# Expert rows returned by adding scatters into two sums per token, in a top-4 mixture-of-experts kernel

**Profiler page.** How to read it: one execution, slowest core, us unless ns; L and a number is a source line. 1 busy time by engine, 2 the same in 40 slices (tenths; PEclk the granted TensorE clock), 3 DMA queues, 4 the chain that set the end, 5 groups by cost and what they waited for, 6 DMA issues and landing times.

```text
span 1092.5 us, 19916 instructions
## 1 busy us (share of the span) xinstructions
PE 937.5 (86%) x4896; PEld 709.9 (65%) x4897; DVE 634.6 (58%) x2281; ACT 399.6 (37%) x984; POOL 392.8 (36%) x442
## 2 busy tenths in 40 slices
PE   2689999899999998999999986999999999999600
PEld 1568787687776776777777765666666666666400
DVE  7565564524434335687888886755555555555456
ACT  4133322213222234554657642453333333333200
POOL 6700000000000001165655666565566666665500
PEclk9899989989999999796989995799999999999855
DMA  9200199999999609111111121232222222222297
GB/s 268 61 6 7 32 270 227 226 220 222 219 217 218 135 12 225 50 48 42 56 45 49 55 67 62 78 96 73 76 76 78 78 76 72 80 76 73 76 280 204
DMA packets 110320, 123.68 MB, mean 113 GB/s; under 512 B 11773, under 2 KB 100649, under 8 KB 109675
## 3 DMA queue, kind: packets, MB, share of 16 engines
q1 hardware_dynamic: 92526, 92.88, 37.7%
q0 software_dynamic: 13824, 27.21, 7.6%
q10 hardware_dynamic: 3904, 2.78, 1.0%
HBM read 45.79 MB, written 76.15 MB: 112 GB/s over the span
## 4 chain that ended last, share of the span: by engine, by line
PE 68%; DVE 15%; issue 6%; DMA 5%; ACT 3%; POOL 2%; ACTq 0%; DVEq 0%; SPq 0%; POOLq 0%
PE wide L1338 15%; PE bank L1357 7%; PE wide L1134 7%; PE bank L1152 6%; PE wide L1005 4%; DMA out<-inner 3%; PE wide L1285 3%; PE bank L1347 3%; PE bank L1329 2%; PE bank L1011 2%; PE wide L1263 2%; PE bank L1143 2%; PE bank L1247 2%; PE bank L1055 1%; PE bank L1068 1%
## 5 line engine op out<-in xcount | busy, mean ns | idle before, releaser
L1338 PE MATMUL wide<-early,inner 97*128 (+1 forms) x512 | 193.3, 500 | 5.5 <-issue 5.1
L495 POOL TENSOR_TENSOR inner<-inner 113x384 f32<-113x384 f32 x16 | 16.0, 997 | 405.9 <-DVE inner L1914 405.8
L513 POOL DMA_INDIRECT slots<-rows,slot_s x128 | 125.7, 982 | 66.7 <-issue 34.2
L545 POOL DMA_INDIRECT ycomb<-inner,dest x116 | 116.8, 1007 | 54.4 <-issue 49.4
L1338 PEld LDWEIGHTS wide<-early,inner 97*128 97x128 f32 (+1 forms) x512 | 90.0, 192 | 53.0 <-issue 15.8
L1357 PE MATMUL bank<-early,inner 97*128 (+1 forms) x512 | 108.5, 334 | 0.7 <-DVE inner L2047 0.7
L798 ACT COPY inner<-bank 96x256 f32<-96x256 f32 x128 | 47.1, 368 | 148.8 <-PE bank L1329 148.7
L1134 PE MATMUL wide<-rows,xT 97*113 (+1 forms) x256 | 96.9, 502 | 1.9 <-issue 1.9
L2032 DVE COPY inner<-inner 128x1 f32<-128x1 f32 x116 | 17.9, 154 | 126.4 <-PE wide L1338 95.0
L556 POOL TENSOR_TENSOR inner<-inner 128x192 f32<-128x192 f32 x116 | 67.5, 581 | 64.2 <-ACT inner L805 35.7
L1357 PEld LDWEIGHTS bank<-early,inner 97*128 97x128 f32 (+1 forms) x512 | 80.9, 191 | 5.4 <-issue 2.2
(11 more groups left out here) (306 smaller groups left out, 1870.8 us busy)
## 6 DMA issues: line engine op xcount, KB each, us to landing
slots<-early SPq DMA_DIRECT2D x116, 388.0 KB, 10.9
inner<-slots SPq DMA_DIRECT2D x128, 97.0 KB
inner<-ycomb SPq DMA_DIRECT2D x16, 672.0 KB
early<-in_m SPq DMA_DIRECT2D x1, 4608.0 KB
rows<-in_x SPq DMA_DIRECT2D x4, 864.0 KB, 7.5
rows<-in_f SPq DMA_DIRECT2D x2, 1728.0 KB
out<-inner ACTq DMA_DIRECT2D x16, 168.0 KB
early<-in_m SPq DMA_DIRECT2D x1, 2304.0 KB
```

The source lines that it names most:

```text
L513: G.indirect_dma_start(out=slots_d, out_offset=bass.IndirectOffsetOnAxis(ap=slot_s[:, t, k:k + 1], axis=0), in_=rowbuf[:, slot, k, :], in_ ...
L545: G.indirect_dma_start(out=ycomb_d, out_offset=bass.IndirectOffsetOnAxis(ap=dest[:, slot, :], axis=0), in_=ys[:, slot % 2, :], in_offset=N ...
L1338: ins = pe.matmul(up[slot % 2][:, 0:2 * I1], xTm[0:nrow, slot % 2, k, :], m1[0:nrow, bass.ds(e, 1), k, :], start=(k == 0), stop=(k == 1))
```

**Starting point.**

- median of 3 runs: 1095.13 us (1093.82 to 1096.78)
- profiled execution: 1094.75 us, span 1092.5 us
- busy in the span: PE, DVE, ACT, POOL: 937.5, 634.6, 399.6, 392.8 us
- mean granted clock of TensorE: 0.913 of full speed
- loop of 116 blocks: first to last scatter issue: 734.0 to 1032.0 us
- reads of `ycomb`, first to last issue: 1034.4 to 1079.0 us
- DMAs that fill `slots`: 116 of 388 KB, 8 of 194 KB, 4 of 97 KB
- GB/s moved in the slices of the fill, about 164 to 355 us: 217 to 227
- first load of the experts' weights issued: 408.2 us
- GpSimd's first operation of the router stage: 416.9 us
- reads of `ycomb`: 16 of 672 KB and 16 of 6 KB
- stores of the output: 16 of 168 KB and 16 of 1.5 KB

**Task.**

```python
def _L1_ffn_ref(x, scale, gate_w, gate_b, w1, b1, w2, b2):
    E, K, I = (16, 4, 192)
    xf = x.astype(jnp.float32)
    t = xf * jax.lax.rsqrt(jnp.mean(xf * xf, axis=-1, keepdims=True) + EPS) * scale
    t = t.reshape(-1, Hx)
    g = t @ gate_w.T + gate_b
    vals, idx = jax.lax.top_k(g, K)
    w = jax.nn.softmax(vals, axis=-1) / K
    full_w = jnp.zeros((T, E), jnp.float32).at[jnp.arange(T)[:, None], idx].set(w)
    h = jnp.einsum('th,ehf->tef', t, w1) + b1
    h = _swiglu(h)                 # x_glu * sigmoid(1.702 * x_glu) * (x_lin + 1), clipped
    y = jnp.einsum('tei,eih->teh', h, w2) + b2
    out = jnp.einsum('teh,te->th', y, full_w) * K
    return x + out.astype(x.dtype).reshape(Bx, Sx, Hx)
```

**Patch.**

`ycomb` holds two rows per token in place of four. A block's scatter no longer overwrites its destination rows but adds to them (`compute_op=ALU.add`); blocks of even number go to a token's first row, odd ones to its second. A scatter waits until the previous one of the same parity has landed. `ycomb` must start from zeros, so SyncE's queue writes it in full behind the fill of `slots`, with 6 more DMAs: 11,904 rows of 768 bytes, 9.1 MB. In the loop the product of the activation moves from GpSimd to VectorE, the weighing from VectorE to ScalarE, and there are four result buffers in place of two. The last stage reads two rows per token and adds once before `h`. The list of semaphores loses `fin_b` and is left out of the diff.

```diff
--- before.py
+++ after.py
@@ -50,10 +50,12 @@
 LOTS = ((0, 8), (8, 14), (14, 24), (24, 32))
 QUART = B // 4
 HALF = B // 2
-DUMP = TOPK * N * B
+DUMP = N * B
+SUMS = 2
+LINES = (SUMS * (DUMP + (E1 + 2) * 128) + 127) // 128 * 128
 PADS = E1 + 2
 FOUR = 4
-PREFILLS = 1 + (CAP + 127) // 128 * (E1 // FOUR) + SPARE // 2
+PREFILLS = 1 + (CAP + 127) // 128 * (E1 // FOUR) + SPARE // 2 + (LINES + 16 * 128 - 1) // (16 * 128)
 WTOK = 3 * C + HEADS
 LN_EPS = 1e-5
 TTT_EPS = 1e-6
@@ -188,7 +190,7 @@
 
         slots_d = nc.dram_tensor("slots", [SLOTS, RW], F32, kind="Internal").ap()
         patch_bank = [bank[2 + g % 2] if g < AHEAD else bank[2] for g in range(PATCHES)]
-        ycomb_d = nc.dram_tensor("ycomb", [DUMP + PADS * 128, C], F32, kind="Internal").ap()
+        ycomb_d = nc.dram_tensor("ycomb", [LINES, C], F32, kind="Internal").ap()
 
 
         h = sb("h", [N, B, C])
@@ -346,14 +348,13 @@
         pr = inner([128, 2, I1])
         ac = inner([128, 2, I1])
         aT, xTm = (bench[0:KA, 512 * q:512 * q + 512].rearrange("p (s h n) -> p s h n", s=2, h=2) for q in range(2))
-        ys = bench[:, 1024:1024 + 2 * C].rearrange("p (s c) -> p s c", s=2)
+        ys = bench[:, 1024:1024 + 4 * C].rearrange("p (s c) -> p s c", s=4)
         spread_q = qT[:, :, :, :].rearrange("p a b c -> p (a b c)")
         spread_x = xT[:, :, :, :, :].rearrange("p a b c d -> p (a b c d)")
         ys_early = [spread_q[:, n * C:n * C + C] if n < 9 else spread_x[:, (n - 9) * C:(n - 8) * C] for n in range(EARLY)]
         dest_early = sb("dest_early", [128, EARLY, 1], I32)
-        yc = inner([N, 4, 2, TOPK * C], again=True)
-        ya = inner([N, 2, 2 * C])
-        yb = inner([N, 2, C])
+        yc = inner([N, 4, 2, SUMS * C], again=True)
+        ya = inner([N, 2, C])
         yo = inner([N, 2, 2, C])
         dest = sb("dest", [128, 4, 1], I32)
 
@@ -413,6 +414,11 @@
                 sp.dma_start(slots_d[low:low + 256, :].rearrange("(j p) w -> p j w", p=128), fill[:, E1:PADS, :])\
                   .then_inc(S["prefilled"], 16)
 
+            for low in range(0, LINES, 16 * 128):
+                count = min(16, (LINES - low) // 128)
+                sp.dma_start(ycomb_d[low:low + count * 128, :].rearrange("(j p) c -> p j c", p=128), fill[:, 0:count, 0:C])\
+                  .then_inc(S["prefilled"], 16)
+
             sp.wait_ge(S["ffn_stat"], B)
             sp.dma_start(rowbuf[96:128].rearrange("p s k w -> p (s k w)"), zero_d).then_inc(S["filled"], 16)
             sp.wait_ge(S["prefilled"], 16 * PREFILLS)
@@ -450,8 +456,8 @@
             def load_choices(turn, j):
                 t, slot, _ = at(turn, j)
                 when(sp, S["fin_a"], t - 3)
-                chosen = ycomb_d[bass.ds(t * (2 * N * TOPK), 2 * N * TOPK), :]\
-                    .rearrange("(i p k) c -> p i (k c)", i=2, k=TOPK)
+                chosen = ycomb_d[bass.ds(t * (2 * N * SUMS), 2 * N * SUMS), :]\
+                    .rearrange("(i p s) c -> p i (s c)", i=2, s=SUMS)
                 sp.dma_start(yc[0:NL, slot], chosen[0:NL]).then_inc(S[f"loaded{slot}"], 16)
                 sp.dma_start(yc[NL:N, slot], chosen[NL:N]).then_inc(S[f"loaded{slot}"], 16)
 
@@ -529,40 +535,26 @@
             def send_early(n):
 
                 pool.wait_ge(S["moe_ys"], n + 1)
+                when(pool, S[f"moe_out{n % SUMS}"], 16 * (n // SUMS))
                 pool.sem_inc(S["going"], 1)
                 G.indirect_dma_start(
                     out=ycomb_d, out_offset=bass.IndirectOffsetOnAxis(ap=dest_early[:, n, :], axis=0),
-                    in_=ys_early[n], in_offset=None).then_inc(S[f"moe_out{n % 2}"], 16)
-
-            for n in range(EARLY - 2):
+                    in_=ys_early[n], in_offset=None, compute_op=ALU.add).then_inc(S[f"moe_out{n % SUMS}"], 16)
+
+            for n in range(EARLY):
                 send_early(n)
 
             def send_back(turn, j):
 
-                n, slot, _ = at(turn, j)
+                n, slot, half = at(turn, j)
                 pool.wait_ge(S["moe_ys"], n + 1)
+                pool.wait_ge(S[f"moe_out{slot % SUMS}"], 16 * half)
                 pool.sem_inc(S["going"], 1)
                 G.indirect_dma_start(
                     out=ycomb_d, out_offset=bass.IndirectOffsetOnAxis(ap=dest[:, slot, :], axis=0),
-                    in_=ys[:, slot % 2, :], in_offset=None).then_inc(S[f"moe_out{slot % 2}"], 16)
-
-            def moe(turn, j):
-                n, slot, _ = at(turn, j)
-                pool.wait_ge(S["moe_p"], n + 1)
-                pool.wait_ge(S["moe_sig"], n + 1)
-                if fresh(turn, j):
-                    pool.wait_ge(S["moe_act"], n)
-                when(pool, S["moe_aT"], n - 1)
-                G.tensor_tensor(ac[:, slot % 2, :], pr[:, slot % 2, :], sg[:, slot % 2, :], ALU.mult)\
-                 .then_inc(S["moe_act"], 1)
-                if fresh(turn, j):
-                    send_early(turn * 4 + j - 2)
-                else:
-                    send_back(turn, j - 2)
-
-            over_blocks(pool, moe)
-            send_back(BLOCKS // 4 - 1, 2)
-            send_back(BLOCKS // 4 - 1, 3)
+                    in_=ys[:, slot, :], in_offset=None, compute_op=ALU.add).then_inc(S[f"moe_out{slot % SUMS}"], 16)
+
+            over_blocks(pool, send_back)
 
 
         @block.scalar
@@ -823,6 +815,14 @@
                 when(act, S["moe_y"], n - 1)
                 nc.scalar.activation(aT[0:HC, n % 2].rearrange("p h n -> p (h n)"), bank[1][0:HC, 0:256], ACT.Identity,
                                      scale=0.5).then_inc(S["moe_aTs"], 1)
+
+            def moe_weigh(turn, j):
+                n, slot, half = at(turn, j)
+                act.wait_ge(S["moe_y"], n + 1)
+                if not (isinstance(turn, int) and turn == FIRST):
+                    act.wait_ge(S[f"moe_out{slot % SUMS}"], 16 * (half - 1))
+                nc.scalar.activation(ys[:, slot, :], bank[3][:, 0:C], ACT.Identity, scale=weight[:, slot, :])\
+                    .then_inc(S["moe_ys"], 1)
 
             def early_weigh(n):
                 act.wait_ge(S["moe_y"], n + 1)
@@ -920,9 +920,13 @@
                     moe_aTs(turn, j - 1)
                 if fresh(turn, j):
                     early_weigh(EARLY - 2 + j)
+                else:
+                    moe_weigh(turn, j - 2)
 
             over_blocks(act, moe)
+            moe_weigh(BLOCKS // 4 - 1, 2)
             moe_aTs(BLOCKS // 4 - 1, 3)
+            moe_weigh(BLOCKS // 4 - 1, 3)
 
 
             def store(turn, j):
@@ -2030,7 +2034,7 @@
                 if not (isinstance(turn, int) and turn == FIRST):
                     when(dve, S[f"moe_out{slot}"], 16 * (half - 1))
                 V.tensor_copy(weight[:, four, :], xb[:, four, C + 1:C + 2])
-                V.tensor_copy(dest[:, four, :], xb[:, four, C:C + 1])
+                V.tensor_scalar(dest[:, four, :], xb[:, four, C:C + 1], float(SUMS), float(four % SUMS), ALU.mult, ALU.add)
                 V.tensor_scalar(al[:, slot, 0:I1], up[slot][:, 0:I1], LIMIT, None, ALU.min)
                 V.tensor_scalar(al[:, slot, I1:2 * I1], up[slot][:, I1:2 * I1], -LIMIT, LIMIT, ALU.max, ALU.min)\
                  .then_inc(S["moe_al"], 1)
@@ -2039,13 +2043,13 @@
                 V.scalar_tensor_tensor(out=pr[:, slot, :], in0=al[:, slot, I1:2 * I1], scalar=1.0, in1=al[:, slot, 0:I1],
                                        op0=ALU.add, op1=ALU.mult).then_inc(S["moe_p"], 1)
 
-            def moe_weigh(turn, j):
-                n, slot, half = at(turn, j)
-                dve.wait_ge(S["moe_y"], n + 1)
-                if not fresh(turn, j):
-                    when(dve, S[f"moe_out{slot % 2}"], 16 * half)
-                V.tensor_scalar(ys[:, slot % 2, :], bank[3][:, 0:C], weight[:, slot, :], None, ALU.mult)\
-                 .then_inc(S["moe_ys"], 1)
+            def moe_product(turn, j):
+                n, four, _ = at(turn, j)
+                slot = four % 2
+                dve.wait_ge(S["moe_sig"], n + 1)
+                dve.wait_ge(S["moe_p"], n + 1)
+                when(dve, S["moe_aT"], n - 1)
+                V.tensor_tensor(ac[:, slot, :], pr[:, slot, :], sg[:, slot, :], ALU.mult).then_inc(S["moe_act"], 1)
 
             def moe_act(n):
 
@@ -2064,7 +2068,7 @@
                 when(dve, S["moe_sig"], n - 1)
                 when(dve, S["moe_ys"], n - 3)
                 V.tensor_copy(weight[:, n % 4, :], xb[:, n % 4, C + 1:C + 2])
-                V.tensor_copy(dest_early[:, n, :], xb[:, n % 4, C:C + 1])
+                V.tensor_scalar(dest_early[:, n, :], xb[:, n % 4, C:C + 1], float(SUMS), float(n % SUMS), ALU.mult, ALU.add)
                 V.tensor_scalar(al[:, slot, 0:I1], up[slot][:, 0:I1], LIMIT, None, ALU.min)
                 V.tensor_scalar(al[:, slot, I1:2 * I1], up[slot][:, I1:2 * I1], -LIMIT, LIMIT, ALU.max, ALU.min)\
                  .then_inc(S["moe_al"], 1)
@@ -2245,26 +2249,20 @@
 
             def moe(turn, j):
                 moe_gate(turn, j)
```

(20 more changed lines are left out.)

**Estimate beforehand.** It took TensorE to bound the loop (2.56 us a block) and DMA the last stage. Last stage -18, loop -6, zero fill and later last scatter +2: 1095 - 18 - 6 + 2 = 1073 us, range 1064 to 1105.

**Effect.** The kernel now needs 5.3% more time.

The changed kernel takes 1153.78 us (median, 1152.05 to 1158.06) beside 1095.31 us before: 1.053 times as long, 95% interval 1.0505 to 1.0562.

| stretch | before, us | after, us | difference |
|---|---|---|---|
| start to the first scatter of the loop | 734.0 | 736.8 | +2.8 |
| first to last scatter of the loop (115 steps) | 298.0 | 370.0 | +72.0 |
| last scatter to the end | 60.5 | 45.0 | -15.5 |
| span | 1092.5 | 1151.8 | +59.3 |

What follows compares the result with a forecast made beforehand.

Steps and rivals of the forecast that it cites:

- The last stage gives back 18 us, less 1 for the later landing of the last scatter: Last stage: 5.5 MB less read at 280 GB/s saves 20 us, about 2 lost again; last scatter perhaps 1 later.
- The zero fill costs 0 to 1 us: Before the loop: 9.1 MB of added zeros end near 414 us, just ahead of GpSimd's router work near 417.
- The 42 us for the zeros: Zero fill: time to write 9.1 MB at the fill's rate of some 218 GB/s, ending near 414 us.
- The loop gains 6 us, by four result buffers and a freer GpSimd: Loop: four buffers and a product off GpSimd return about 6 of the 10 us TensorE idles.
- A landing of up to 3.7 us holds nothing: Loop, order of scatters: two sums share a scatter's turn, 1.9 us a block against 2.56; landings up to 3.7 us harmless.
- The moved operations shorten the path: Loop: product off GpSimd helps return the 6 us; ScalarE, busy 111 of 297 us, takes one more operation a block.
- The strongest case for a slower kernel: Loop: a 5 us landing makes 3.2 us a block, adding 74 us to 1079, so 1153 us; slower had 0.20.

**Why the prediction was wrong.**

The main cause of the slower time is the longer landing of an adding scatter, in a wait that the diff left as it was. VectorE's gate, which clips a block's product up and copies its weight and destination list, may rewrite a list only when the scatter four blocks back has landed, and ScalarE weighs a block only behind the sigmoid of the block two further on. So a landing, a gate, a sigmoid, a weighing and the issue of the next scatter form a ring over two blocks. An adding scatter lands 3.6 us after GpSimd starts it, a plain one after 2.4, and the ring grew from at most 5.2 us (the loop before ran at 2.59 us a block, for the most part at TensorE's pace) to 6.4 us for two blocks. The loop went from 298.0 to 370.0 us; with plain scatters in the changed kernel it took 312.7, so 57.3 us are the addition's. That the wait of the gate closes the ring is shown by two more kernels: with eight lists in place of four, everything else added and ordered as in the changed kernel, it took 1067.1 us; with four lists in the same unrolled loop 1156.3 us, beside 1153.8 for the changed kernel and 1095.3 for the one before.

Point by point:

- **The last stage gives back 18 us, less 1 for the later landing of the last scatter.** About right: from the last scatter to the end it went from 60.5 to 45.0 us, 15.5 less. Its middle ran at 280 GB/s with a DMA share of 1.05 before, and at 222 GB/s and 0.79 after: the engines are no longer full there, which fits the little less that came back.
- **The zero fill costs 0 to 1 us.** Right in its effect: GpSimd's router stage began at 417.5 us in place of 416.9. In the other kernels with this fill it began between 416.1 and 420.5. The 42 us for the zeros were too many: they moved at up to 328 GB/s, where the forecast had taken the 218 of the fill ahead of them, about 30 us for 9.1 MB (an estimate from the windows), and ended before 390 us, by 405 in the other kernels.
- **Between the router and the loop nothing was counted.** The loop's first scatter came 2.8 us later in the two traces; the cause is open.
- **The loop gains 6 us, by four result buffers and a freer GpSimd.** Wrong, and this is the step that failed: the loop lost 72.0 us. I had read the waits of VectorE for a scatter, 31.4 us in 30 places, as waits for a result buffer. In the trace of the kernel before they stand at L2032, the first operation of the gate, not at L2047, the weighing: the gate waits there to rewrite the destination list, of which the change keeps four. In VectorE's program the weighing of block n stands behind the gate of block n+2, and the two wait for the same landing, so doubling the result buffers `ys` alone could not remove the wait.
- **A landing of up to 3.7 us holds nothing.** Wrong: it was 3.6, and the loop took 3.22 us a block in place of 2.59. That limit was worked out for one cycle only, the order of the scatters, of which only one runs at a time in each of the two sums. It also counted GpSimd's 1.0 us beside the landing, which the landing already holds. That cycle is loose enough: with eight lists it was kept, held GpSimd 33.3 us in 37 places, and the loop ran at 2.45 us a block.
- **The moved operations shorten the path.** Not so: with plain scatters in the changed kernel the loop took 312.7 us against 298.0 before. In part of that loop the ring with the weighing behind the sigmoid sets the pace, 5.3 to 5.6 us for two blocks; in part TensorE's own order does, 10.8 us for four blocks against 10.4 before. What each gives is not separated. Of the 72.0 us of the loop, 14.7 so came with the moved operations and the rest of the change and 57.3 with the addition. Counted the other way round, with the adding scatters kept and the work back on its old engines, the kernel took 1149.5 us and its loop 361.7: 63.7 for the addition and 8.3 for the move. Either way the addition is much the larger.
- **The strongest case for a slower kernel gave 1153 us, near the 1153.8 measured, but for another reason.** It took a landing of 5 us and the order of the scatters. The landing was 3.6 and the ring another one; the agreement of the numbers is luck. What it had right is that the duration of a landing sits in a ring whose length is shared by two blocks.

With the weighing of a block put ahead of that sigmoid, and four lists still, the kernel took 1105.4 us: that removes the ring through ScalarE, and a longer one through TensorE's order, 10.96 us for four blocks, then binds. Both contain the gate's wait, and both are gone with eight lists, where TensorE is busy 277.7 us of the loop's 282.1. That run comes near what the forecast had assumed, a loop at TensorE's pace and a last stage of half the reading: 1067.1 us beside the 1073 forecast. It is not the forecast's own sum: its loop is 15.9 us shorter than before, not 6, and how much of that is the unrolling to eight blocks was not run alone.

The start of the loop lay between 736.8 and 743.7 us in the traces of the changed kernels, for reasons that these runs don't separate; the loops themselves, from first to last scatter, are not touched by it.

**What to carry to other kernels.**

When a diff makes an asynchronous step longer, list every resource that its completion gives back, the small index lists as well as the data buffers, and for each follow the whole ring through the programs of the engines in order, in blocks of lag; the ring's length divided by its blocks is to be held against the pace of the busiest engine. Where two resources are given back by the same landing and both are needed to go on, deeper buffers for one of them leave the wait where it was, as `ys` did here beside `dest`. The line in front of which an engine waited is the first hint at which of them it was; the waits in the code behind that line show the rest.

**What the runs showed of the hardware.**

- An adding indirect scatter of 128 rows of 768 bytes kept GpSimd for 1.56 us, a plain one 1.0 us (0.97 in the changed kernel made plain), and landed after 3.6 us from its start against 2.4 (2.3). The fit in the Trainium skill, "DMA: Bandwidth & Descriptors", section "Anatomy of one DMA — SWDGE (gpsimd) path", of 2.0 us and the bytes over 436 GB/s gives 2.2 us as an estimate for the 98,304 bytes; the plain scatter's 2.4 agrees, the adding one's 3.6 is well above it.
- The software queue's packets rose from 13,824 to 26,112 for the same 27.21 MB, 96 more for each of the 128 scatters, and their time from 7.6% of 1092.5 us to 14.4% of 1151.8 us on 16 engines: about 1,325 more engine microseconds, 10.4 a scatter, or 0.65 us if spread over 16 engines. With plain scatters in the changed kernel both were back, at 13,824 packets and 7.5%. Together with the 0.55 us more on GpSimd the 0.65 come to the 1.2 us of the longer landing, but no run shows that it is made up so.
- The wait of a scatter for the one before it in the same sum cost GpSimd 33.3 us in 37 places in the kernel with eight lists, off the critical path. The Trainium skill, "DMA: Bandwidth & Descriptors", section "Rules for kernel authors", says that an accumulating DMA reads its destination and writes it later, with nothing holding the bytes in between, so that the earlier DMA's semaphore is to be waited for. What happens without the wait was not run here.
- In the changed kernel rows of 768 bytes from `fill`, in DMAs of 1,536 KB, went out at up to 328 GB/s; those of 776 bytes ahead of them, in DMAs of 388 KB, at 230 to 238 in the slices of the fill (217 to 227 in the kernel before). Whether the length of the row or the size of the DMA makes the difference was not tried.
